# Attention results kept in feature order through memory, with their reciprocals spread over rows and multiplied in the projection

## The chip, the cores and the metric

The kernel runs on one core of one Trainium2 chip. The metric is the device time of one execution in microseconds. Three executions of the kernel before were timed: 3926.06, 3929.29 and 3931.80 us, median 3929.29.

## The reference

A transformer block with conditioning, followed by a rotation in a 64-dimensional basis. B = 2 sequences of T = 2048 tokens, D = 576 features, H = 16 heads of HD = 36, everything in float32:

```
ada = silu(cond) @ w_ada + b_ada            # six vectors of 576 for each sequence
q, k, v = split((modulate(ln(x)) @ w_qkv + b_qkv))
a = softmax(q @ k.T / sqrt(36)) @ v         # 16 heads x 2 sequences
x = x + gate_a * (a @ w_proj + b_proj)
h = gelu(modulate(ln(x)) @ w_fc1 + b_fc1) @ w_fc2 + b_fc2
x = x + gate_f * h
U = qr(P).Q;  R = expm(skew(silu(cond) @ W.T + b))
out = x + ((x @ U) @ R - x @ U) @ U.T
```

## The kernel before

The program is a sequence of stages, each a block of its own on all engines, with a barrier between them: setup (conditioning vectors, the expm), qkv, attention, projection, mlp. Float32 products are made from a high and a low part in float32r, so that a product costs three matmuls (`split_passes`).

**Attention** goes through 32 heads (16 heads of 2 sequences), each in 8 phases. In a phase TensorE makes 8 half blocks of transposed scores (L964, `scoresT`), and between them 8 blocks of scores of a later head from which VectorE takes the row maxima (L984 and L1112, through four shared PSUM banks). ScalarE makes exponentials of the scores (L918), and TensorE then makes the weighted sums of the phase before (L976), into one PSUM bank `av`. The values carry a column of ones, so rows 0 to 35 of the sum are the head's result in feature order and row 36 is the sum of the exponentials; the same again from row 64 for the next 512 tokens. ScalarE evacuates `av` into `outT` twice a head, one half of 1024 queries each (L910, in front of the exponentials of phases 1 and 5). What goes through the shared banks, and in which phase, is set by `agenda` (L738) from small tables; `OUT_AT` (L723) puts the four transposes of an evacuated half (`out_half`, L991) behind the scores of phases 1 and 5. VectorE reads the transposed half from the bank, takes reciprocals of the sums (L1133), multiplies (L1140) and gives the bank back. The SP queue, which carries out its issues in order, stores a head's result once a head as [tokens, features] (L839), beside the loads of q and k stacks (L821), the row of maxima (L827), the values (L834), and the splitting of the weights to come (L846, L855). Behind the last head the sign and rotation matrices are finished in a short tail on TensorE and VectorE (L1042 to L1182).

**Projection** goes through 8 blocks of 512 tokens, the middle six in a hardware loop. Per block: load the attention result as tokens (`attn_tok`, L1251) and x (`x_resid`, L1255); 20 transposes into five PSUM banks (L1364, `trans_ps<-attn_tok`); high parts by ScalarE (L1312) and low parts by VectorE (L1448), both from the banks; 70 matmuls for five columns of the result (L1402); gating by ScalarE (L1321, `projT`); transposes back to tokens (L1417, L1424); VectorE adds the residual (L1488, L1490) and takes statistics (L1495, L1499); transposes of the new x (L1364, `trans_ps<-x_resid`), which go to memory as `x2T`; the normalised x (L1466) is transposed (L1364, `trans_ps<-x_norm_c`) in the middle of the next block's matmuls, in front of column 3, modulated (L1330), split in high and low parts (L1473, L1477) and stored for the mlp (L1259, L1260, L1267). The attention transposes of the next block stand behind a block's last matmul, in front of its own transposes back. VectorE's order in a block is: normalise the block before, low parts of the next block's attention result, residual, statistics. The first block also waits for the biases (`bias_in`), which are issued behind the attention result and the projection weights.

## Time and profile before

| | |
|---|---|
| profiled execution, own time | 3937.2 us |
| its span, first to last instruction | 3935.5 us |
| median of three timed executions | 3929.29 us |
| TensorE matmul busy | 3744.5 us (95%) |
| TensorE weight load busy | 2443.6 us (62%) |
| VectorE busy | 2084.7 us (53%) |
| ScalarE busy | 1417.9 us (36%) |
| mean granted TensorE clock | 0.968 of full speed |
| DMA | 307224 packets, 375.97 MB, 96 GB/s in the mean; 184067 packets under 512 B |

Matmuls overlap in time, so a busy TensorE is not one at its peak. In the rows below, "idle before" or a bracket behind a row is how long that engine stood still ahead of the instruction, and who ended it. PE is TensorE's matmul, PEld its weight load, DVE VectorE, ACT ScalarE, SPq the SP queue's issue of a DMA. Attention lies at about 590 to 2621 us, the projection at 2621 to 2890 us.

### The profile page before, as it was taken

The numbers are of one execution on the slowest core, as the hardware profiler recorded it, in microseconds if no ns is written. First come the engines' busy times: TensorE is split into PE (matmuls) and PEld (weight loads), VectorE is DVE, ScalarE is ACT, GpSimd is POOL, SyncE is SP. The second block draws the span as 40 slices with busy tenths as digits, with TensorE's granted clock in tenths as the row PEclk, the third lists the DMA queues.
The fourth block names the chain that finished last, engine by engine and source line by source line (L and its number), as shares of the span: only waits on it lengthen the run. The fifth ranks groups of instructions, "written<-read, shape, count | busy, mean of one in ns | idle before, by whom it ended". The sixth has DMA issues, their size and how long they took to land. (4 is left out here: it accounts for less than half of the span.)

```text
span 3935.5 us, 46079 instructions
## 1 busy us (share of the span) xinstructions
PE 3744.5 (95%) x16886; PEld 2443.6 (62%) x16886; DVE 2084.7 (53%) x4372; ACT 1417.9 (36%) x2612; POOL 95.1 (2%) x81
## 2 busy tenths in 40 slices
PE   5799989999999999999999999979969999999998
PEld 2688855555555555555555555447757877788775
DVE  4455557676767676766767676515522222222322
ACT  1122204555555555555555555534411111111111
POOL 0000000000000000000000000000000000000000
PEclk8899978999999999999999999989989999999998
DMA  5344441232222223122222323045663343433432
GB/s 171 100 145 145 145 129 24 49 72 56 64 43 54 69 50 71 31 66 66 54 46 51 72 50 69 7 140 193 215 221 113 110 133 121 134 124 104 139 96 78
DMA packets 307224, 375.97 MB, mean 96 GB/s; under 512 B 184067, under 2 KB 194307, under 8 KB 293350
## 3 DMA queue, kind: packets, MB, share of 16 engines
q1 hardware_dynamic: 306782, 373.59, 33.1%
q8 instruction: 106, 1.74, 0.2%
q14 instruction: 72, 0.59, 0.1%
q10 hardware_dynamic: 264, 0.05, 0.0%
HBM read 252.94 MB, written 119.33 MB: 95 GB/s over the span
## 5 line engine op out<-in xcount | busy, mean ns | idle before, releaser
L1112 DVE TENSOR_REDUCE max_parts<-shared 128x1 f32<-128x512 f32 x2048 | 1247.5, 682 | 555.3 <-PE shared L984 555.2
L918 ACT ACTIVATE probs<-scoresT 128x512 f32<-128x512 f32 x2048 | 1056.9, 605 | 784.9 <-PE scoresT L964 772.1
L976 PE MATMUL av<-probs,v_stat 128*64 128x512 f32 x4096 | 935.1, 598 | 0.0
L964 PE MATMUL scoresT<-q_stack,k_stack 110*128 110x512 f32 x2048 | 839.0, 412 | 1.9 <-ACT probs L918 1.8
L984 PE MATMUL shared<-k_stack,q_stack 108*128 108x512 f32 x2048 | 796.7, 416 | 2.2 <-DVE basis_step L1100 1.9
L976 PEld LDWEIGHTS av<-probs,v_stat 128*64 128x64 f32 x4096 | 271.4, 136 | 493.6 <-issue 388.4
L964 PEld LDWEIGHTS scoresT<-q_stack,k_stack 110*128 110x128 f32 x2048 | 387.3, 190 | 281.7 <-issue 206.1
L984 PEld LDWEIGHTS shared<-k_stack,q_stack 108*128 108x128 f32 x2048 | 395.4, 193 | 151.8 <-DVE max_parts L1112 75.8
L1811 DVE CAST hid_hi<-hid 128x512 fp32r<-128x512 f32 x144 | 62.9, 437 | 720.5 <-ACT hid L1653 720.5
L1779 PE MATMUL acc<-hid_hi,w_ring 128*128 128x512 f32 x1296 | 418.1, 394 | 11.7 <-DMA w_ring<-w_lo_scratch 9.4
L1653 ACT ACTIVATE hid<-hid_ps,b_fc 128x512 f32<-128x512 f32 x144 | 99.2, 689 | 840.4 <-PE hid_ps L1711 840.4
L1711 PE MATMUL hid_ps<-mlp_x_hi,w_hi 128*128 (+1 forms) x720 | 280.9, 390 | 28.2 <-DMA mlp_x_lo<-xs_lo_scratch 28.2
L1779 PEld LDWEIGHTS acc<-hid_hi,w_ring 128*128 128x128 f32 x1296 | 244.2, 188 | 67.5 <-DMA w_ring<-w_lo_scratch 12.2
L1779 PE MATMUL acc<-hid_lo,w_ring 128*128 128x512 f32 (+1 forms) x720 | 282.6, 392 | 0.0
L1711 PE MATMUL hid_ps<-mlp_x_lo,w_hi 128*128 (+1 forms) x720 | 281.5, 391 | 0.0
L1711 PE MATMUL hid_ps<-mlp_x_hi,w_lo 128*128 (+1 forms) x576 | 225.1, 391 | 0.0
L1711 PEld LDWEIGHTS hid_ps<-mlp_x_hi,w_hi 128*128 128x128 f32 x720 | 135.6, 188 | 64.7 <-issue 28.7
L1711 PEld LDWEIGHTS hid_ps<-mlp_x_lo,w_hi 128*128 128x128 f32 x720 | 135.6, 188 | 30.0
L591 PE MATMUL qk<-x_modT_hi,wqkv_hi 128*128 128x512 f32 x360 | 147.5, 410 | 0.0
L1779 PEld LDWEIGHTS acc<-hid_lo,w_ring 128*128 128x128 f32 (+1 forms) x720 | 127.9, 178 | 27.6
L591 PE MATMUL qk<-x_modT_lo,wqkv_hi 128*128 128x512 f32 x360 | 142.3, 395 | 0.0
L1711 PEld LDWEIGHTS hid_ps<-mlp_x_hi,w_lo 128*128 128x128 f32 x576 | 108.4, 188 | 22.9
(252 smaller groups left out, 2987.9 us busy)
## 6 DMA issues: line engine op xcount, KB each, us to landing
w_ring<-w_hi_scratch SPq DMA_DIRECT2D x144, 288.0 KB, 2.7
w_ring<-w_lo_scratch SPq DMA_DIRECT2D x144, 256.0 KB, 3.3
q_stack<-q_hi_scratch SPq DMA_DIRECT2D x64, 288.0 KB
k_stack<-k_hi_scratch SPq DMA_DIRECT2D x64, 288.0 KB
x_blk<-in_x SPq DMA_DIRECT2D x9, 1152.0 KB, 6.8
w_part<-in_L_cond_w_fc SPq DMA_DIRECT2D x32, 324.0 KB, 4.5
w_hi_scratch<-w_part_hi SPq DMA_DIRECT2D x32, 324.0 KB, 5.6
w_lo_scratch<-w_part_lo SPq DMA_DIRECT2D x32, 324.0 KB, 5.2
```

Of the source, the lines that this page charges most:

```text
L591: last = pe.matmul(qk[m % RING][:, :], w, xx, start=(n == 0), stop=(n == len(passes) - 1))
L918: act.activation(pr[i % RING][:, x * 512:(x + 1) * 512], sc[(2 * i + x) % SCORES][:, :], ACT.Exp, scale=SCALE).then_inc(exp_done, 1)
L964: pe.matmul(sc[i % SCORES][:, :], k[u][0:STK + 2, m * P:(m + 1) * P], q[u][0:STK + 2, x * 512:(x + 1) * 512], start=True, stop=True).then_ ...
L976: last = pe.matmul(av[x * VW:(x + 1) * VW, :], vst[n % 2][:, m, :], pr[i % RING][:, x * 512:(x + 1) * 512], start=(m == 0), stop=(m == KT ...
L984: pe.matmul(bk[:, :], q[u][0:STK, qt * P:(qt + 1) * P], k[u][0:STK, kc * MAXW:(kc + 1) * MAXW], start=True, stop=True).then_inc(use_done, 1)
L1112: dve.tensor_reduce(mxp[:, qt, kc:kc + 1], bk[:, :], op=ALU.max, axis=AX.X).then_inc(use_free, 1)
L1653: act.activation(hb[:, f % 2, :], hp[f % HR][:, :], ACT.Gelu_apprx_tanh, bias=b1[:, f:f + 1]).then_inc(s["g_ready"], 1)
L1711: last = pe.matmul(hp[f % HR][:, :], w, xx, start=(x == 0), stop=(x == len(passes) - 1))
L1779: last = pe.matmul(acc[0:r, m, :], w2[:, f % WR, c0:c0 + r], xx[:, f % 2, :], start=(f == 0 and x == 0), stop=(f == FT - 1 and x == len(pa ...
L1811: dve.tensor_copy(hh[:, f % 2, :], hb[:, f % 2, :]).then_inc(s["hh_ready"], 1)
```

## The change

**In attention** the halves are no longer transposed and normalised. Each evacuated half goes to memory as it is, in feature order: for each 512 queries the 36 result rows into `attnT` and the row of sums into `sums`, four DMAs a half. Once a head the SP queue loads the sums of the head before as 128 x 16, VectorE takes 2048 reciprocals in one instruction behind its last item of the head, and the SP queue stores them. ScalarE's evacuation now waits for the stores of the same half of the head before.

**In the projection** a block's attention result is loaded in feature order straight into five chunks, with double buffers; 22 further loads put each head's reciprocals on all rows of its features (a row of 512 values read 36 times or fewer, wherever a head or a chunk of 128 ends). VectorE multiplies the two, in front of the residual, ScalarE takes the high parts from SBUF, and VectorE makes the low parts behind the residual instead of ahead of it. The block's first column of matmuls waits chunk by chunk for the low parts. The loads of a block are issued two blocks ahead. The 20 attention transposes of each block are gone. The hardware loops of four engines are written out.

In attention on TensorE, at the end of phase 5 of the first head (`shared` is a bank of scores for maxima, `scoresT` the transposed scores, `av` the weighted sums), before:

```order
L984 MATMUL shared<-k_stack,q_stack 128x512
L964 MATMUL scoresT<-q_stack,k_stack 128x512
L994 MATMUL shared<-ident,outT 128x128 x4
L976 MATMUL av<-probs,v_stat 64x512 x8
L964 MATMUL scoresT<-q_stack,k_stack 128x512
```

and after, at the same place:

```order
L1002 MATMUL shared<-k_stack,q_stack 128x512
L982 MATMUL scoresT<-q_stack,k_stack 128x512
L994 MATMUL av<-probs,v_stat 64x512 x8
L982 MATMUL scoresT<-q_stack,k_stack 128x512
L1002 MATMUL shared<-k_stack,q_stack 128x512
```

The four transposes between the last scores and the weighted sums are gone (L994 is another line in the two kernels).

In the projection on VectorE, the rest of the first block behind its own low parts, before:

```order
L1448 TENSOR_TENSOR attnT_lo<-trans_ps,attnT_hi 128x512 x4
L1448 TENSOR_TENSOR attnT_lo<-trans_ps,attnT_hi 64x512
L1488 TENSOR_TENSOR x_resid<-trans_ps,x_resid 128x512 x4
L1490 TENSOR_TENSOR x_resid<-trans_ps,x_resid 128x4x64
L1495 BN_STATS st_c<-x_resid 128x6 x8
L1499 BN_AGGR mv_c<-st_c 128x2 x4
```

and after:

```order
L1446 TENSOR_TENSOR attnT_in<-attnT_in,recip_rows 128x512 x5
L1493 TENSOR_TENSOR x_resid<-trans_ps,x_resid 128x512 x4
L1495 TENSOR_TENSOR x_resid<-trans_ps,x_resid 128x4x64
L1452 TENSOR_TENSOR attnT_lo<-attnT_in,attnT_hi 128x512 x4
L1452 TENSOR_TENSOR attnT_lo<-attnT_in,attnT_hi 64x512
L1502 BN_STATS st_c<-x_resid 128x6 x8
L1505 BN_AGGR mv_c<-st_c 128x2 x4
```

Five multiplications stand where the low parts stood, and the low parts have moved behind the residual.

On the SP queue, from the start of the projection stage, before:

```order
L1251 DMA attn_tok<-attn_scratch 128x4x576
L1252 DMA attn_tok<-attn_scratch 128x4x64
L1189 DMA wp_hi<-wp_hi_scratch 128x4x576
L1190 DMA wp_hi<-wp_hi_scratch 64x576
L1191 DMA wp_hi<-wp_lo_scratch 64x576
L1193 DMA wp_lo<-wp_lo_scratch 128x4x576
L85 DMA b_proj<-in_L_cond_b_proj 128x4x1
```

and after, the start and the end of the first block's loads:

```order
L1265 DMA attnT_in<-attnT_scratch 128x4x512
L1267 DMA attnT_in<-attnT_scratch 64x512 x2
L1270 DMA recip_rows<-recips_scratch 36x512 x3
L1270 DMA recip_rows<-recips_scratch 20x512
L1270 DMA recip_rows<-recips_scratch 16x512
...
L1270 DMA recip_rows<-recips_scratch 28x512
L1270 DMA recip_rows<-recips_scratch 36x512
L1189 DMA wp_hi<-wp_hi_scratch 128x4x576
L1190 DMA wp_hi<-wp_hi_scratch 64x576
```

25 loads stand ahead of the projection's weights and biases where two stood.

```diff
-OUT_AT = {1: 1, 5: 0}
...
+            def store(n, qb):
+                sp.wait_ge(oT_ready, n * NQB + qb + 1)
+                for x in range(2):
+                    cols = slice(qb * QB + x * 512, qb * QB + (x + 1) * 512)
+                    sp.dma_start(g["attnT"][n * HD:(n + 1) * HD, cols], oT[qb][x * VW:x * VW + HD, :]).then_inc(out_st[qb], 16)
+                    sp.dma_start(g["sums"][n:n + 1, cols], oT[qb][x * VW + HD:x * VW + HD + 1, :]).then_inc(out_st[qb], 16)
+            def load_sums(n):
+                for qb in range(NQB):
+                    sp.wait_ge(out_st[qb], 64 * (n + 1))
+                if n > 1:
+                    sp.wait_ge(recips_out, 16 * (n - 1))
+                sp.dma_start(sums[:, n % 2, :], g["sums"][n].rearrange("(p j) -> p j", p=P)).then_inc(sums_in, 16)
+            def store_recips(n):
+                sp.wait_ge(recips_ready, n + 1)
+                sp.dma_start(g["recips"][n].rearrange("(p j) -> p j", p=P), recips[:, n % 2, :]).then_inc(recips_out, 16)
...
             for n in range(NH):
                 if n:
-                    store(n - 1)
+                    store(n - 1, 1)
                     if n + 1 < NH:
                         load_values(n + 1)
                 if n % 2:
                     store_weights(n // 2)
                     if n + 1 < NH:
                         load_weights(n // 2 + 1)
+                store(n, 0)
+                if n:
+                    load_sums(n - 1)
                 if n + 1 < NH:
                     max_row(n + 1)
+                if n:
+                    store_recips(n - 1)
                 if n + STACKS < NH:
                     load_stacks(n + STACKS)
-            store(NH - 1)
-            for u in range(2):
-                sp.wait_ge(out_st[u], 16 * NH // 2)
+            store(NH - 1, 1)
+            load_sums(NH - 1)
+            store_recips(NH - 1)
+            sp.wait_ge(recips_out, 16 * NH)
             sp.wait_ge(w_out, 96 * SPLITS)
...
+                if n:
+                    act.wait_ge(out_st[qb], 64 * n)
                 act.activation(oT[qb][:, :], av[:, :], ACT.Copy).then_inc(oT_ready, 1)
...
-            def out_half(n, qb, bk):
-                pe.wait_ge(oT_ready, n * NQB + qb + 1)
-                for t in range(4):
-                    last = pe.transpose(bk[:, t * P:(t + 1) * P], oT[qb][:, t * P:(t + 1) * P], ident[:, :])
-                last.then_inc(use_done, 1)
...
-            def normalise(n, qb, bk):
-                ps = bk[:, :].rearrange("p (t x c) -> p x t c", x=2, c=VW)
-                dve.reciprocal(rc[:, :, :], ps[:, :, :, HD]).then_inc(rc_done, 1)
-                dve.wait_ge(rc_done, n * NQB + qb + 1)
-                if qb == 0 and n > 1:
-                    dve.wait_ge(out_st[n % 2], 16 * (n // 2))
-                o = ob[n % 2][:, qb * 8:(qb + 1) * 8, :].rearrange("p (x t) d -> p x t d", x=2)
-                for x in range(2):
-                    last = dve.tensor_tensor(o[:, x], ps[:, x, :, 0:HD],
-                                             rc[:, x, :].rearrange("p (t a) -> p t a", a=1).broadcast_to([P, 4, HD]), ALU.mult)
-                last.then_inc(ob_ready, 1)
-                dve.wait_ge(ob_ready, n * NQB + qb + 1)
-                dve.sem_inc(use_free, 1)
+            def reciprocals(n):
+                dve.wait_ge(sums_in, 16 * (n + 1))
+                if n > 1:
+                    dve.wait_ge(recips_out, 16 * (n - 1))
+                dve.reciprocal(recips[:, n % 2, :], sums[:, n % 2, :]).then_inc(recips_ready, 1)
...
-            from_bank("out", NH - 1, 1)
+                    if n and p == PHASES - 1:
+                        reciprocals(n - 1)
+            reciprocals(NH - 1)
...
+def head_rows():
+    cuts = sorted(set(range(0, D, HD)) | set(range(0, D, P)) | {D})
+    once = [(f // P, f % P, f % P + e - f, f // HD) for f, e in zip(cuts, cuts[1:])]
+    return once + [(c, p0 + rows(c), p1 + rows(c), h) for c, p0, p1, h in once if c == KC - 1]
+HEAD_ROWS = head_rows()
+IN_PARTS = 3 + len(HEAD_ROWS)
...
             def load_attention(it):
-                src = av[bass.ds(it, 1)].rearrange("a p t d -> p (a t) d")
-                sp.dma_start(oi[:, :, 0:D], src).then_inc(s["o_in"], 16)
-                sp.dma_start(oi[:, :, D:KC * P], src[:, :, full * P:D]).then_inc(s["o_in"], 16)
+                r0, cols = it // BPB * D, slice(it % BPB * BLK, it % BPB * BLK + BLK)
+                u = it % 2
+                sp.dma_start(oi[:, u, 0:full, :], g["attnT"][r0:r0 + full * P, cols].rearrange("(c p) n -> p c n", p=P)).then_inc(o_in[u], 16)
+                for p0 in (0, tail):
+                    sp.dma_start(oi[p0:p0 + tail, u, full, :], g["attnT"][r0 + full * P:r0 + D, cols]).then_inc(o_in[u], 16)
+                for c, p0, p1, h in HEAD_ROWS:
+                    of = g["recips"][it // BPB * H + h:it // BPB * H + h + 1, cols]
+                    sp.dma_start(rb[p0:p1, u, c, :], bass.AP(tensor=of.tensor, offset=of.offset, ap=[[0, p1 - p0], [1, BLK]])
+                                 ).then_inc(o_in[u], 16)
...
                 if nxt:
-                    s.wait(sp, "o_tr", it * KC + KC)
-                    load_attention(it + 1)
+                    if it + 2 < NBLK:
+                        s.wait(sp, "o_lo", it * KC + KC)
+                        load_attention(it + 2)
...
-                    s.wait(act, "o_tr", it * KC + c + 1)
-                    act.activation(oh[:, c, :], tp[c][:, :], ACT.Copy).then_inc(s["o_hi"], 1)
+                    s.wait(act, "o_norm", it * KC + c + 1)
+                    act.activation(oh[:, c, :], oi[:, it % 2, c, :], ACT.Copy).then_inc(s["o_hi"], 1)
...
+                        if m == 0 and n % 3 == 0:
+                            s.wait(pe, "o_lo", it * KC + n // 3 + 1)
                         last = pe.matmul(hp[m % HR][0:r, :], w, xx, start=(n == 0), stop=(n == len(passes) - 1))
                     last.then_inc(s["p_done"], 1)
-                if nxt:
-                    if prev:
-                        attention_transposes(it + 1)
-                    else:
-                        first_transposes(it + 1)
                 s.wait(pe, "p_ready", it * KC + KC)
                 for t in range(TPB):
-                    if nxt:
-                        s.wait(pe, "o_lo", it * KC + KC + t + 1)
-                    else:
+                    if prev:
                         s.wait(pe, "xm_ready", it * KC - KC + t + 1)
                     for c in range(full):
                         last = pe.transpose(tp[t][:, c * P:(c + 1) * P], pT[:, c, t * P:(t + 1) * P], ident[:, :])
                     last.then_inc(s["b_done"], 1)
...
+            def attention_scaled(it):
+                u = it % 2
+                dve.wait_ge(o_in[u], IN_PARTS * 16 * (it // 2 + 1))
+                for c in range(KC):
+                    dve.tensor_tensor(oi[:, u, c, :], oi[:, u, c, :], rb[:, u, c, :], ALU.mult).then_inc(s["o_norm"], 1)
...
                 if nxt:
-                    attention_lo(it + 1)
+                    attention_scaled(it + 1)
...
+                if nxt:
+                    attention_lo(it + 1)
...
-            with dve.Fori(0, NBLK - 2) as i:
+            for i in range(NBLK - 2):
```

## Rows read from the trace of the kernel before

**Rows 1.** Busy time by window (us, busy of each engine, PEclk, DMA share, GB/s):
```profile
613.00:2614.00 2001.00, 1997.46 (x8643) 1052.10 (x8643) 1347.50 (x2757) 1086.10 (x2108) 71.20 (x30) 1.00 0.23 53
2784.00:2812.00 28.00, 25.82 (x152) 21.02 (x152) 16.76 (x38) 12.79 (x21) 0.00 (x0) 1.00 0.62 220
2812.00:2841.00 29.00, 27.09 (x150) 22.03 (x148) 16.17 (x37) 13.04 (x21) 0.00 (x0) 0.94 0.59 211
2622.00:2636.00 14.00, 4.37 (x20) 4.13 (x20) 0.87 (x2) 2.99 (x5) 0.00 (x0) 0.62 0.99 307
```

**Rows 2.** Timeline of TensorE in one head (start us, us, engine, line, operation):
```profile
1300.97 3.65 PE L976 MATMUL av<-probs,v_stat 128*64 128x512 f32 x16
1308.47 0.66 PE L994 MATMUL shared<-ident,outT 128*128 128x128 f32 x4
1309.06 3.65 PE L976 MATMUL av<-probs,v_stat 128*64 128x512 f32 x16
...
1324.71 3.65 PE L976 MATMUL av<-probs,v_stat 128*64 128x512 f32 x16
1332.26 3.65 PE L976 MATMUL av<-probs,v_stat 128*64 128x512 f32 x16
```

**Rows 3.** Timeline of one projection block in the middle, engine by engine:
```profile
2755.95 2.40 PE L1364 MATMUL trans_ps<-ident,x_resid 128*128 128x128 f32 x20 [2.07 <-DVE x_resid L1490]
2767.74 2.34 PE L1364 MATMUL trans_ps<-ident,x_norm_c 128*128 128x128 f32 x20
...
2778.83 2.36 PE L1417 MATMUL trans_ps<-ident,projT 128*128 128x128 f32 x16
2781.12 0.66 PE L1424 MATMUL trans_ps<-ident,projT 128*128 128x128 f32 x4
2783.85 0.87 PE L1364 MATMUL trans_ps<-ident,x_resid 128*128 128x128 f32 x6 [2.07 <-DVE x_resid L1490]
...
2772.67 3.10 DVE L1477 TENSOR_TENSOR x_modT_lo_c<-x_modT_c,x_modT_hi_c 128x512 fp32r<-128x512 f32 x5
...
2780.99 2.47 DVE L1488 TENSOR_TENSOR x_resid<-trans_ps,x_resid 128x512 f32<-128x512 f32 x4
2783.39 0.41 DVE L1490 TENSOR_TENSOR x_resid<-trans_ps,x_resid 128x256 f32<-128x256 f32 x1
...
2776.71 0.77 ACT L1321 ACTIVATE projT<-proj_ps,gated_bias,modv 64x512 f32<-64x512 f32 x1 [2.45 <-PE proj_ps L1402]
```

**Rows 4.** Timeline, first and seventh start of the transposes of x_resid:
```profile
2669.16 1.09 PE L1364 MATMUL trans_ps<-ident,x_resid 128*128 128x128 f32 x8 [1.39 <-DVE x_resid L1490]
...
2841.27 0.98 PE L1364 MATMUL trans_ps<-ident,x_resid 128*128 128x128 f32 x7 [2.06 <-DVE x_resid L1490]
```

**Rows 5.** Timeline from the last evacuation of attention into the projection's second block:
```profile
2613.00 0.60 ACT L910 ACTIVATE outT<-av 128x512 f32<-128x512 f32 x1 [6.15 <-PE av L976]
...
2615.20 0.39 SPq L839 DMA_DIRECT2D attn_scratch<-out_tok  x1
...
2621.06 0.20 DVE L1182 COPY URI<-scoresT 64x64 f32<-64x64 f32 x1
2621.68 0.39 SPq L1251 DMA_DIRECT2D attn_tok<-attn_scratch  x1
...
2636.42 0.16 DVE L1455 TENSOR_TENSOR gated_bias<-modv,b_proj 128x4 f32<-128x4 f32 x1 [13.49 <-DMA b_fc<-in_L_cond_b_fc]
...
2640.16 0.76 PE L1402 MATMUL proj_ps<-attnT_hi,wp_hi 128*128 128x512 f32 x1 [7.95 <-issue]
...
2661.52 3.51 PE L1364 MATMUL trans_ps<-ident,attn_tok 128*128 128x128 f32 x20 [2.65 <-DMA attn_tok<-attn_scratch]
```

**Rows 6.** Single lines of the SP queue (ns of one issue, min/median/max) and a landing:
```profile
L821 SPq DMA_DIRECT2D q_stack<-q_hi_scratch x64: 318/360/378, 546.1 to 2422.5; - x64
...
L1267 SPq DMA_DIRECT2D xs_hi_scratch<-x_modT_hi_c x8: 1225/1239/1362, 2690.5 to 2882.5; - x8
...
L827 SPq DMA_DIRECT2D q_stack<-neg_maxT x64: 503/552/1387, 603.7 to 2537.4; - x64
...
DMA to landing us min/median/max: 1.8/1.9/3.3
```

More of the change, by code:

```diff
@@ L1351, in _ @@
             iteration(0, False, True)
-            with act.Fori(0, NBLK - 2) as i:
+            for i in range(NBLK - 2):
                 iteration(i + 1, True, True)
@@ L1365, in transposes @@
                 last.then_inc(s[done], 1)
-            def attention_transposes(it):
-                s.wait(pe, "o_in", 32 * it + 32)
-                for c in range(KC):
-                    s.wait(pe, "xm_ready", (it - 2) * KC + c + 1)
-                    transposes(oi, c, P, "o_tr")
             def norm_transposes(it):
@@ L1431, in _ @@
             iteration(0, False, True)
-            with pe.Fori(0, NBLK - 2) as i:
+            for i in range(NBLK - 2):
                 iteration(i + 1, True, True)
@@ L1502, in _ @@
             iteration(0, False, True)
-            with dve.Fori(0, NBLK - 2) as i:
+            for i in range(NBLK - 2):
                 iteration(i + 1, True, True)
```

47 lines of the change are left out of this document (14 added, 33 removed).

## The prediction, written before the changed kernel was run

> **What bounds the kernel now.** I read the stretches by window first, then the order of time inside one attention head and inside one projection block, then the seam between the two stages, and last the DMA queue's own rows.
>
> The windows [rows 1] show the attention stage: TensorE busy 1997.46 of 2001 us at full clock, VectorE 1347.50, ScalarE 1086.10, DMA share 0.23. Whatever leaves TensorE there leaves the span; whatever leaves the others does not. Inside a head, a group of scores and row maxima and a group of weighted sums alternate. Two groups of weighted sums with nothing but those between them start 1324.71 and 1332.26, 7.55 us apart; with the four output transposes between them they start 1300.97 and 1309.06, 8.09 us apart, and the transposes stand directly in front of the second [rows 2]. By the code there are 32 heads with two such groups of four each, 64 in all.
>
> The projection is less plain. A block in the middle takes 2755.95 to 2783.85 = 27.9 us from one start of the transposes of x_resid to the next; the row shows them waiting 2.07 us for VectorE's residual add (L1490) [rows 3]. So at that place VectorE ends last, and before it (2767.74 to 2781.78, norm transposes to the last projT transpose) TensorE hardly stops. The whole run of six such intervals is 2669.16 to 2841.27 = 172.1 us, 28.7 each [rows 4]: one at full clock takes 27.9, others lose a little to a clock of 0.94 over their window [rows 1].
>
> At the seam [rows 5] everything is a chain: last evacuation ends 2613.60, VectorE's last normalisation hands to the store at 2615.20, the basis tail on TensorE and VectorE ends 2621.26, the first projection load is issued 2621.68, the biases (issued last of ten) are there at 2636.42, the first matmul runs 2640.16.
>
> **Attention, part by part.** Removed: 64 groups of four transposes on TensorE, 64 reciprocals and 128 multiplications on VectorE. 63 groups stand inside the loop and one behind it. Price: 8.09 - 7.55 = 0.54 us each, 63 x 0.54 = 34.0 us [rows 2]. The VectorE work goes for nothing, because VectorE is idle a third of the stage. Bounds: nothing, if the 0.54 us belongs to something else in these groups (rival C), and 63 x 0.59 = 37 us, from the transposes' start to the next weighted sum. I take 34.0.
>
> Added there, on the queues: per head four result stores (36 x 512 and 1 x 512, twice), one load of sums, one store of reciprocals, in place of one store of 288 KB. The queue issues 36-row transfers in 0.36 us [rows 6] and issues only some fifteen things a head. ScalarE's evacuation now also waits for the stores of one head earlier, issued a whole head (2001 / 32 = 62.5 us) before; nothing is late behind it. VectorE waits once a head for the sums behind its last row maximum; the load of them is issued behind the stores of the middle evacuation (nearly three groups, over 20 us, earlier) against a landing of 1.9 us for a small transfer [rows 6]. Cost nothing; if that cover failed, the next head's maxima and TensorE behind them would wait.
>
> **The seam.** The last stores leave at 2613.6 (four issues, about 1.8 us), land 1.9 us after the last (the 8 KB transfer's landing, at most 3.3), the sums load takes as long again, the reciprocal 0.2, and only then VectorE goes on to the basis tail, which took 2615.20 to 2621.26 = 6.1 us. So the first projection load is issued between 2626.0 (1.9 each) and 2629 (3.3 each), not 2621.68. I take 2626.7, 5 us later.
>
> From that issue to the biases it was 14.7 us. Now 25 loads stand ahead instead of 2: three of attnT, 22 of reciprocal rows. If the DMA engines limit (share 0.99 at 307 GB/s in that stretch, rows 1), the 22 loads, 640 rows x 2 KB = 1.3 MB, add 4.3 us. If the queue's issue limits, 23 x 0.45 (between the 0.36 and 0.55 us of rows 6) to 0.6 us add 10.3 to 13.8. I take 8, since part of today's issue time is waiting for the full engines: biases at 2626.7 + 14.7 + 8 = 2649.4. Behind them VectorE does 0.6 us of gated biases, five multiplications of 128x512 (3.1 us, as the five low parts of x_modT, rows 3) and the first low part (0.7): first matmul at 2653.8, 13.6 us later. Bounds +9.2 and +21.8.
>
> Block 0 gives back some: 2640.16 to 2669.16 is 29.0 us. Its matmuls end 2.65 us before 2661.52, at 2658.87, so take 18.7. Then today come a DMA wait, 20 transposes, the low parts and the residual. After the change: 0.9 us until the last column is gated, 2.95 us for the projT transposes (2778.83 to 2781.78), 0.5 for the last add: 23.1 us, 5.9 less. The second block's loads are in by then. Seam and block 0 together: +13.6 - 5.9 = **+7.7** (bounds +3.3 and +15.9).
>
> **A block in the middle.** Let S be the start of the norm transposes (2767.74). VectorE is through the low parts of x_modT at S + 8.0. New there: five multiplications, 3.1 us (between the 0.43 us casts, 2.1 us for five, and 3.5 at 0.69 each with no overlap). Then the residual adds, 2.8 us (2780.99 to 2783.80), which no longer stand behind the low parts of attention. So the next x_resid transposes start at S + 8.0 + 3.1 + 2.8 + 0.1 = S + 14.0. TensorE's own path: last column gated at S + 9.7 (2777.48), projT transposes 2.95, last add: S + 13.2. VectorE ends last, by 0.8. From there to the next S it was 2755.95 to 2767.74 = 11.8. Block: 25.8 instead of 27.9, 2.1 us less; the 2.35 us of attention transposes are gone, but 0.1 + 0.9 us until the gate, and 0.8 for VectorE, come out from behind them. Six intervals: **-12.6** (bounds 6 x -1.7 and 6 x -2.9). The last block has no next one, nothing changes in it.
>
> The low parts of attention now run beside the x_resid transposes, 0.6 us a chunk against 0.68 us of TensorE per chunk in the first column: hidden. Statistics move back by 3.1 us: x_norm_c would be ready 9.5 us after the residual, TensorE wants it at 11.8. If that cover of 2.3 us were gone, each microsecond counts six times. Loads for block n+2 go out a whole block early. The queue has 25 + 1 + 5 + 2 issues a block: 25 x 0.45 + 4.7 = 16 us of 25.8, with 1.24 for the one slow store of rows 6 and about 0.5 for each of the other seven. Unrolled loops cost nothing: attention is written out and TensorE does not stop for it.
>
> **Sum.** -34.0 + 7.7 - 12.6 = -38.9 us. Against the profiled execution, 3937.2 us (span 3935.5): 3898.3. The median of the runs shown is 3929.3, 7.9 below it; the difference applied there gives **3890 us**. Its own range is 3878 to 3902.
>
> **Rivals.** A: *the transfers eat the projection's gain.* A block moves 28 x 220 GB/s = 6.2 MB now; with the reciprocal rows 7.4 MB in 25.8 us, 287 GB/s; the DMA share rises from 0.62 to 0.81 [rows 1], and bursts at a share of 1 delay x_resid or the stores' buffers. For: 307 GB/s at 0.99 is close. Against: the tightest transfer, x_resid, is issued first and has about 13 us (from x_norm_c at S - 2.3 to the adds at S + 11.1). Price: the six intervals stay at 28.7 and the seam at its upper bound, -34.0 + 15.9 = -18 us, 3911 us. The Trainium skill (DMA: Bandwidth & Descriptors, "Why a DMA increments its semaphore by 16") says that a transfer runs on the largest number of engines up to 16 that divides its slowest dimension, 12 for 36 rows; by that an estimate puts 53 of the 640 rows on the first engine instead of 40, and a share of about 0.86 there. No row here shows single engines.
>
> B, the other side: *the SP queue becomes the bound.* The 22 small loads stand in one in-order queue ahead of the block's stores. One 64-row store, third in a row, takes 1.24 us to issue every time (L1267, rows 6). At 1.24 each the queue needs 25 x 1.24 + 4.7 = 35.7 us a block, 7.8 more than 27.9, x 6 = +47; the seam becomes 2626.7 + 14.7 + 23 x 1.24 + 4.4 = 2674.3, 34.1 later, less block 0's 5.9 = +28; sum -34 + 47 + 28 = +41, on the median 3970 us. With p us per issue the sum is -34 + 23 p - 0.3 + 6 x (25 p + 4.7 - 27.9) = 173 p - 173.5: it decides from p = 1.0. Against: 36-row transfers of four times the bytes take 0.36, one behind the other. The Trainium skill (same page, "Bandwidth") warns that transfers under 64 KB are dominated by their descriptors and gives a fixed cost near 2 us; were that serial, an estimate is 50 us a block; the trace's small transfers are issued at 0.36 to 0.55 us while each takes 1.9 to land, so they overlap, and it speaks for B only weakly.
>
> C: *the 0.54 us is the evacuation's, not the transposes'.* The groups with transposes are also the ones in which ScalarE evacuates. Then attention gains nothing: +7.7 - 12.6 = -5, 3924 us. Against: in rows 2 the transposes occupy exactly that slot.
>
> **Numbers.** Forecast 0.70, A 0.20, B 0.05, C 0.05. 0.2% (8 us) is about what can be told from no change: faster 0.90 (forecast, A), same 0.05 (C), slower 0.05 (B). The range 3878 to 3914 holds the forecast's own range and A.
>
> **What would show it.** Groups of weighted sums in attention spaced 7.55 us where now 8.09, a head 1.1 us shorter; the first projection load 5 us after where the evacuation puts it now; first matmul about 40 us behind the last evacuation instead of 26.6; x_resid intervals of 25.8 us with the wait put down to VectorE. Wrong would be: intervals above 28, queue issues of reciprocal rows near 1 us, or TensorE waiting for attnT_lo or x_norm_c.

## The result, and the profile after

The changed kernel took 3921.07 us (median of seven runs, 3913.14 to 3930.07), the kernel before 3931.52 us beside it (seven runs, 3926.06 to 3933.11). The ratio is 0.9973, with a 95% interval of 0.9960 to 0.9986: faster by some 10 us, where 39 were forecast, and outside the range of 3878 to 3914. Taken again later, in twelve runs, it was 3914.68 us against 3929.84 (0.9965, 0.9951 to 0.9978). The profiled execution took 3921.07 us, its span is 3919.3.

Busy time by window of the changed kernel, in the columns of [rows 1]: the attention loop, the seam, two projection blocks, and 7 us in the middle of attention.

```profile
612.00:2608.00 1996.00, 1974.63 (x8365) 1020.70 (x8361) 1357.98 (x2588) 1085.68 (x2097) 71.41 (x30) 1.00 0.21 54
2622.00:2640.00 18.00, 0.00 (x0) 0.00 (x0) 0.00 (x0) 0.00 (x0) 0.00 (x0) 0.50 0.96 259
2697.00:2722.50 25.50, 22.99 (x130) 18.75 (x130) 19.53 (x44) 12.98 (x21) 0.00 (x0) 1.00 0.97 319
2722.50:2748.00 25.50, 23.01 (x130) 18.75 (x130) 19.52 (x44) 12.98 (x21) 0.00 (x0) 1.00 0.92 311
1192.00:1199.00 7.00, 6.20 (x20) 2.94 (x22) 4.93 (x9) 2.39 (x4) 0.11 (x1) 0.76 0.00 0
```

The first row has the whole puzzle. 252 transposes are gone from attention and it is as long as before, since TensorE now stands idle in it for 21 us; in [rows 1] it stood idle for 3.5. Cut by events, the spans stand like this (us; the third column is experiment e1 below):

| stretch | before | after | e1 |
|---|---|---|---|
| start to the first weighted sum | 619.0 | 611.3 | 617.8 |
| attention loop, first to last weighted sum | 1994.0 | 1996.6 | 1960.1 |
| end of it to the first projection load | 8.7 | 12.7 | 12.6 |
| first load to first matmul | 18.5 | 27.9 | 26.8 |
| first matmul to first transposes of x_resid | 29.0 | 23.5 | 23.0 |
| six intervals between blocks | 172.1 | 152.9 | 155.2 |
| the rest | 1094.2 | 1094.4 | 1091.7 |

The first line is the same code in all kernels and varied from 607.8 to 623.0 us over the runs; 7.7 us of the 16.2 between the two spans are such chance.

What stands against TensorE in attention, by groups (busy us and mean ns, then the idle time before them), of the changed kernel:

```profile
L994 PE MATMUL av<-probs,v_stat 128*64 128x512 f32 x4094 | 940.0, 601 | 0.0
L1002 PE MATMUL shared<-k_stack,q_stack 108*128 108x512 f32 x1952 | 748.5, 404 | 19.1 <-DVE max_parts L1121 19.1
```

The scores for the row maxima wait 19.1 us for VectorE to take maxima and free a bank, though by the windows VectorE is idle a third of the time. The groups of weighted sums say where. Phases 1 and 5 are as forecast (7.55 us from start to start). In odd heads another group is too long, the one behind the elimination step, which `LU_AT` puts at the end of phase 2:

```profile
1177.22 3.65 PE L994 MATMUL av<-probs,v_stat 128*64 128x512 f32 x16
1185.30 3.65 PE L994 MATMUL av<-probs,v_stat 128*64 128x512 f32 x16
1196.12 4.07 PE L994 MATMUL av<-probs,v_stat 128*64 128x512 f32 x16
1204.09 3.65 PE L994 MATMUL av<-probs,v_stat 128*64 128x512 f32 x16
```

1177.22 to 1185.30, with the step's own matmuls, is 8.08 us as before. 1185.30 to 1196.12 is 10.82 us, where the same group of the head took 7.56 in the kernel before. It is the same in all 15 heads in which weights are split, 8.73 to 10.82 us. VectorE there, and then GpSimd, same kernel:

```profile
1187.15 0.15 DVE L1105 SCALAR_TENSOR_TENSOR lu_pivot<-lu_pivot,basis_X 1x1 f32<-1x1 f32 x1
1187.33 0.15 DVE L1107 RECIPROCAL lu_pivot<-lu_pivot 1x1 f32<-1x1 f32 x1
1187.52 1.19 DVE L1108 TENSOR_SCALAR basis_stepT<-basis_X,lu_pivot 1x63 f32<-1x63 f32 x1
1188.74 3.41 DVE L1109 TENSOR_SCALAR basis_step<-basis_X,lu_pivot 1x63 f32<-1x63 f32 x1
1192.08 3.06 DVE L1121 TENSOR_REDUCE max_parts<-shared 128x1 f32<-128x512 f32 x5
```

```profile
1187.27 1.40 POOL L913 CAST w_part_hi<-w_part 128x1458 fp32r<-128x1458 f32 x1 [122.50 <-DMA w_part<-in_L_cond_w_proj]
1188.74 3.36 POOL L915 TENSOR_TENSOR w_part_lo<-w_part,w_part_hi 128x1458 fp32r<-128x1458 f32 x1
```

A scaling of 63 values on one partition takes 3.41 us. It starts with GpSimd's subtraction and ends 0.05 us behind it; the one before it ends with GpSimd's cast. Over all 65 steps the trace before has at most 242 ns, the trace after 3274 (minimum, median, maximum in ns; a row of each):

```profile
L1099 DVE TENSOR_SCALAR basis_stepT<-basis_X,lu_pivot x65: 240/241/242, 560.5 to 2604.2; 1x63 f32<-1x63 f32 x65
```

```profile
L1108 DVE TENSOR_SCALAR basis_stepT<-basis_X,lu_pivot x65: 241/241/3274, 552.4 to 2599.1; 1x63 f32<-1x63 f32 x65
```

Why do they meet now? The SP queue says it. The same head before (evacuation of its last half starting at 1179.21) and after (1173.38):

```profile
1185.45 0.40 SPq L839 DMA_DIRECT2D attn_scratch<-out_tok  x1
1185.89 1.05 SPq L834 DMA_DIRECT2D v_stat<-value_scratch  x1
1187.04 2.31 SPq L855 DMA_DIRECT2D w_hi_scratch<-w_part_hi  x1
```

```profile
1174.96 0.26 SPq L837 DMA_DIRECT2D sums_scratch<-outT  x1
1175.26 0.39 SPq L830 DMA_DIRECT2D v_stat<-value_scratch  x1
1175.75 2.34 SPq L865 DMA_DIRECT2D w_hi_scratch<-w_part_hi  x1
```

Before, the store at the head of the queue waited for VectorE's normalised tokens, and the weights behind it with it: they left 7.8 us behind the start of the evacuation. After, the store waits for ScalarE's evacuation alone, and they leave 2.4 us behind it. What follows them through the queue, the load of the next weights, comes as much earlier, and so GpSimd: 13.9 us behind the evacuation instead of 19.8. There VectorE is at the elimination step.

The five maxima at 1192.08 show the rest of the chain. They stood behind the scaling. TensorE had filled the four shared banks and stopped:

```profile
1192.80 0.50 PE L1002 MATMUL shared<-k_stack,q_stack 108*128 108x512 f32 x1 [1.76 <-DVE max_parts L1121]
```

After the stop the granted clock was 0.76 over the window of 1192 to 1199 (last row of the windows above), with matmuls of 0.63 us for 0.40. Five such dips stand in the attention of the profile after, each behind a stop of 1.25 to 2.03 us; ten other stops there, of 0.55 to 1.84 us, have none behind them. The profile before has no stop of 0.5 us there and no dip.

### The profile page after: what moved, and what is told of

It reads as the page before. It is cut to its first block and busy times, and to the rows that moved or that the text cites. A ratio compares the mean times of both kernels' runs of the same rounds, so it can differ in the third digit from the quotient of the medians.

```text
span 3919.3 us, 44990 instructions
## 1 busy us (share of the span) xinstructions
PE 3691.5 (94%) x16470; PEld 2389.9 (61%) x16470; DVE 2124.2 (54%) x4252; ACT 1423.3 (36%) x2612; POOL 94.8 (2%) x81
## 5 line engine op out<-in xcount | busy, mean ns | idle before, releaser
L994 PE MATMUL av<-probs,v_stat 128*64 128x512 f32 x4096 | 940.4, 601 | 0.0
L994 PEld LDWEIGHTS av<-probs,v_stat 128*64 128x64 f32 x4096 | 272.3, 137 | 511.4 <-issue 409.6
```

The costliest lines, as they stand in the source:

```text
L994: last = pe.matmul(av[x * VW:(x + 1) * VW, :], vst[n % 2][:, m, :], pr[i % RING][:, x * 512:(x + 1) * 512], start=(m == 0), stop=(m == KT ...
```

## The experiments

Theory P: GpSimd's weight split, put some 6 us earlier by the shorter wait in the SP queue, lands on VectorE's elimination step and holds it; without that the change brings its 34 us in attention. Rival R: the added transfers, or the absence of the output slots, cost TensorE the same time in another way.

**e1: the split put back.** In odd heads the SP queue waits for the first weighted sums before it stores the weights.

```
                 if n % 2:
+                    sp.wait_ge(av_done, n * SLOTS + GROUPS[0])
                     store_weights(n // 2)
```

> Edit of the changed kernel: in odd heads the SP queue waits for the first four weighted sums of the head (some 8 us) before it stores and loads weight parts, so GpSimd's split of the weights starts about 20 us behind the evacuation, as in the kernel before, not 13. Theory P (GpSimd's split collides in time with VectorE's elimination step, whose two scalings took up to 3274 and 3407 ns against 241, and TensorE waits behind it in 15 heads): all scalings at 241 ns, heads at 61.7 us throughout, about 30 us off attention plus 1.2 us for each dip of the clock that goes with the stalls; median 3884 to 3892. Rival Q (the many small stores and loads of the odd heads slow the row maxima by their traffic or by the queue, whatever GpSimd does): stalls stay in group 3 of odd heads, median within 5 us of 3921. Rival R (the 34 us was never there): median 3921.

Measured: 3888.22 us (3883.56 to 3892.38) against 3926.62, ratio 0.9899 (0.9881 to 0.9916). GpSimd's cast now starts 16.1 to 17.9 us behind the evacuation, behind the elimination step, and no scaling takes more than 244 ns. The attention loop took 1960.1 us, 33.9 less than before. Its groups, in the columns used for after:

```profile
L995 PE MATMUL av<-probs,v_stat 128*64 128x512 f32 x4096 | 935.1, 598 | 0.0
L1003 PE MATMUL shared<-k_stack,q_stack 108*128 108x512 f32 x1952 | 741.4, 400 | 0.0
```

The wait for the maxima is gone, 19.1 to 0.0, and so are the slower matmuls: 4.9 + 7.1 in these groups and 2.0 in the scores. That is 33.1 of the 36.5 us between the two loops; the other 3.4 I didn't trace.

**e2: the step moved instead of the split.** `LU_AT = {1: 0, 7: 1}` for `{2: 0, 7: 1}`, nothing else.

> Edit of the changed kernel: one number, the elimination step of phase 2 moves to phase 1; queue, GpSimd and everything else as they are. Theory P: GpSimd's split now lies beside row maxima only, which read PSUM; scalings 241 ns, heads 61.7 us, median 3884 to 3892, as e1. Rival P2 (GpSimd slows every VectorE instruction that it meets, maxima too): the maxima under GpSimd's work get longer than 0.69 us or wait, stalls of group 3 stay in odd heads at least in part, gain under 15 us. Rival Q: no gain.

Measured: 3890.52 us, ratio 0.9902 (0.9884 to 0.9919), the loop 1959.0. GpSimd still starts its subtraction 13.4 to 15.7 us behind the evacuation, the scalings take at most 244 ns. Repeated as **e10** beside e9:

> The kernel of e2 once more, unaltered, on the same chip and at the same time as e9, as what e9 is set against: 3890 us (3886 to 3894). At the seam e7 and e8 are told apart from it as well: e7 (3892.0) is no different from it if it comes out at 3890, e8 (3883.3) is if its range stays clear of it.

It was 3892.43 us (3882.09 to 3892.76), ratio 0.9903.

**e11: the same move in the kernel before.**

> The kernel before with the elimination step moved from phase 2 to phase 1, and nothing else. Theory P: in the kernel before nothing holds the elimination step, so there is nothing for the move to give back, and the output transposes already stand in phase 1: no change, 3929 us (within 6), which says that e2's 30 us are what GpSimd's split took and not a gain that the move brings to any kernel. Rival: the move itself is worth tens of microseconds: 3900 us.

Measured: 3934.15 us, ratio 1.0010 (0.9998 to 1.0023). The move itself brings nothing; e2's gain is the changed kernel's own.

**e3 and e6: the split put on the step in the kernel before.** Both move the values' load and the weights' store and load of odd heads ahead of the wait for the tokens. e3 lets them go at the evacuation, e6 behind a group of scores. Shortened, with the wait of either kernel (each has only its own):

```
                 if n:
+                    if n % 2:
+                        sp.wait_ge(oT_ready, n * NQB)           # e3
+                        sp.wait_ge(sc_done, n * HALVES + 2 * GROUPS[0] + 6)   # e6
+                        load_values(n + 1); store_weights(n // 2); load_weights(n // 2 + 1)
                     store(n - 1)
```

> Edit of the kernel before: in odd heads the SP queue waits only for the evacuation and then loads the values and stores and loads weight parts, and stores the attention result behind that, so GpSimd's split starts 12 to 14 us behind the evacuation, as in the changed kernel. Nothing else of the change is in it. Theory P: the same long scalings and the same stalls appear in odd heads, +25 to +40 us, median 3956 to 3970. Rival Q (small stores and sums traffic of the change): no change against before, within 4 us. If it is the time at which the result is stored that matters, also no change.

e3 measured 3931.42 us, ratio 1.0011 (0.9999 to 1.0024): expected wrongly. The subtraction started 12.3 to 13.8 us behind the evacuation, ahead of the place. It held only one operation of the step, on a single value, `lu_pivot<-lu_pivot,basis_X`, for up to 2914 ns, and both scalings ran free. So the dose was smaller than meant, 1.2 to 2.8 us in a head, and most of it was covered (table under e12): the loop took 1996.4 us, 2.4 more than before.

> The kernel before, with only the order of the sync queue changed in odd heads: the weight store and the next weight load are issued some 14 us behind the evacuation of the head before (they hang on a group of scores), where the kernel before issues them some 21 us behind it and e3 some 12 us. Nothing of the output transposes, reciprocals or multiplications is moved. Theory P (GpSimd's weight split, 1.40 + 3.36 us, lands on the elimination step at the end of phase 2 and holds VectorE's two scalings until it ends): the scalings rise from some 0.25 us to up to 3.4 us in odd heads, phase 3 grows by about 1 us in the mean, 30 to 40 us in all, so the time is 3955 to 3970 us. Theory Q (the loss belongs to something that only the changed attention has, its more numerous transfers or its missing output slots): no change, 3931 us. If the split's low part comes 16 us or more behind the evacuation, the dose is missed again and the run tells nothing.

e6 measured 3962.41 us (3957.78 to 3965.68) against 3929.84, ratio 1.0076 (1.0058 to 1.0093): 32.6 us slower, by the order and the time of issues in the queue alone. The loop took 2027.8 us, 33.8 more than before, and the rows of after are all there:

```profile
L1102 DVE TENSOR_SCALAR basis_stepT<-basis_X,lu_pivot x65: 241/242/3278, 552.9 to 2630.8; 1x63 f32<-1x63 f32 x65
```

```profile
L987 PE MATMUL shared<-k_stack,q_stack 108*128 108x512 f32 x1954 | 749.7, 404 | 17.9 <-DVE max_parts L1115 17.9
```

Nothing of the change is in this kernel, so rival R falls for the main part of the loss.

**e12: another dose from GpSimd.** `pool.memset(wlo, 0.0)` in place of `pool.tensor_tensor(wlo, wraw, whi, ALU.subtract)`, the order unaltered. The weights' low parts are then zero, so the kernel leaves that part of the result out.

> The changed kernel, its order unaltered, with GpSimd's subtraction (3.36 us, two operands read and one written) replaced by a fill of the same tile with zeros, so the weights' low parts are zero: that part of the computation is changed. The fills of 128 x 1024 took 0.96 us, so this one should take about 1.3 us. Theory: GpSimd's pass holds VectorE's elimination step by its use of the memory; without it only the cast of 1.40 us is left to hold anything, no scaling takes 3 us, phase 3 falls from 5.35 us to 4.5 to 4.7 us in the mean and the time to 3886 to 3893 us. Rival: the time of the elimination step is lost to what the moved transfers do (weights and values that are loaded and stored in these phases), and GpSimd only stands beside it: 3915 to 3921 us as in e5. If a fill holds VectorE as well, the scalings that meet it rise to as much as 1.3 us, and the time lies 3 to 8 us above the lower figure.

Measured: 3893.21 us (3889.68 to 3895.50), ratio 0.9908 (0.9892 to 0.9925), the loop 1961.6. The fill took 1.31 us and held scalings for up to 1345 ns. The transfers are those of after, so it is GpSimd's subtraction, and not the traffic that moved with it, that cost the time. Head by head, with e3, this gives the cover, counted as what the pivot and the two scalings took beyond their 147, 241 and 241 ns, against the group of weighted sums behind them (7.55 us undisturbed):

| extra time of the three | heads | group behind |
|---|---|---|
| e12, up to 1.8 us | 10 | 7.55 to 7.59 |
| e3, 1.2 to 1.6 us | 10 | 7.55 to 7.57 |
| e3, 1.9 to 2.8 us | 5 | 7.72, 7.82, 8.08, 8.55, 8.61 |
| e12, 2.0 to 2.1 us | 5 | 7.56, 7.56, 7.57, 7.86, 7.96 |
| after, 2.9 to 3.4 us | 5 | 8.73 to 9.22 |
| after, 3.5 to 4.4 us | 10 | 9.38 to 10.82 |

The four shared banks cover 1.7 us. e3's five longer groups are longer by the extra time less 1.7 us; in e12 three heads at 2.0 to 2.1 us lost nothing. In after ten of the fifteen groups are longer by the extra time less 1.7 us, to 0.03 us, and the other five by more; added up, 31.1 of the 36.5 us. In after the three operations took 54 us more than undisturbed, in e12 20, and e12's loop is 1.5 us longer than e1's.

**e4 and e5: the form of the scaling.** e4 writes both scalings as an operation on two tensors:

```
-dve.tensor_scalar(stepT, X2[...], pivot, -1.0, ALU.mult, ALU.mult)
+dve.scalar_tensor_tensor(out=stepT, in0=X2[...], scalar=pivot, in1=minus, op0=ALU.mult, op1=ALU.mult)
```

> Edit of the changed kernel: the two scalings of the elimination step are written with a second tensor operand (a row of -1) in place of a constant; times of queue, GpSimd and phases as they are, so that GpSimd's split still lies on them. In the trace of the changed kernel the step's small operations of that kind (L1105) and its reciprocal (L1107) ran at 0.15 us under GpSimd's cast, and only the scalings with a constant waited. Theory P in its narrow form (only VectorE's one-input SBUF to SBUF form is held by GpSimd): both stay under 0.4 us, no stalls, median 3884 to 3892. Rival P3 (any VectorE instruction on SBUF of that size is held while GpSimd works): scalings still up to 3.3 us, median 3921.

Measured: 3908.64 us, ratio 0.9957 (0.9943 to 0.9971); the step is held up to 3306 ns as before. That it was 12 us under after's first median needed a control:

> The changed kernel itself, unaltered, on the same chip and at the same time as the three below, so that they and e4 can be set against it. Expected by every theory: 3921 us again (3915 to 3925), 10 us under the kernel before; attention loop 1994 to 1998 us. If it comes out near 3909 instead, e4's 3909 was no gain of its two-input form; if it stays at 3921, e4's form was worth some 12 us though its elimination step was held as long.

The changed kernel itself measured 3914.68 us, ratio 0.9965 (0.9951 to 0.9978). That is just under the 3915 to 3925 us expected. The intervals overlap, and the attention loops took 1990.2 us in e4 and 1990.7 in e5, so e4 is no different from it: the form doesn't matter while GpSimd reads two operands. The expectation of e4 had taken from one head that `lu_pivot<-lu_pivot,basis_X` (L1105), which reads two tensors, runs free under the cast. In that head (1187.15 above) it had started ahead of the cast. In nine other heads of after the cast held it, for up to 1291 ns, and once the subtraction, for 3332.

**e7 and e8: the seam.** e7 is e2 with the biases issued ahead of the first projection loads; e8 is e2 with five wide loads for the 22. e8 moves the same bytes but spreads one row over each chunk of 128, so heads are scaled with rows that are not their own and its result is not the right one.

> The changed kernel with the elimination step one phase earlier (as in e2), and at the seam the loads of the biases issued ahead of the first loads of the projection, where they stand behind all 22 loads of reciprocals and the weights. Theory: the first matmul of the projection waits for the gated bias, and that for the biases, which are issued last; then the time from the first issue to the first matmul falls from 26.6 us to 21 to 24 us and the whole to 3884 to 3887 us against e2's 3890.5. Rival: the reciprocals or the first rows of the attention's result end last anyway, and each of the loads put in front makes them later: no change or 1 us more.

e7 measured 3891.97 us (3888.90 to 3902.96), ratio 0.9898. The first matmul came 25.3 us behind the first issue instead of 26.6, and now waited for the projection weights; what was put ahead made others late. In the first interval between blocks of the profiled execution, the slowest of the five, VectorE also waited for transfers:

```profile
2669.84 3.10 DVE L1446 TENSOR_TENSOR attnT_in<-attnT_in,recip_rows 128x512 f32<-128x512 f32 x5 [6.03 <-DMA recip_rows<-recips_scratch]
```

That interval took 34.65 us, where after has 25.48. No gain.

> The changed kernel with the elimination step one phase earlier (as in e2), and the 22 loads of reciprocal rows of a block replaced by five loads of 128 rows with the same bytes (each spread from one row of reciprocals, so the heads are scaled with rows that are not their own: that part of the computation is changed). If the issuing of 17 more loads is what the seam pays (0.37 us each), the time from the first issue to the first matmul falls by 4 to 6 us and the whole to 3885 us against e2's 3890.5; if the bytes set it, by 0 to 1 us. The intervals between blocks stay at 25.5 us by both, since VectorE ends last there.

e8 measured 3883.28 us (3879.36 to 3894.68), ratio 0.9885 (0.9865 to 0.9904), which overlaps e10's 0.9887 to 0.9918. From first issue to first matmul it was 28.7 us, no less than the 26.4 to 28.6 of the eight profiles that leave these loads alone. The queue of e8 there:

```profile
2582.00 3.49 SPq L1270 DMA_DIRECT2D recip_rows<-recips_scratch  x5
2592.70 2.87 SPq L86 DMA_DIRECT2D b_proj<-in_L_cond_b_proj  x1
2596.40 3.79 SPq L86 DMA_DIRECT2D b_fc<-in_L_cond_b_fc  x1
```

Seventeen issues fewer, and single ones of the rest took up to 3.79 us. The DMA engines are full there (a share of 1.02 in e8 from 2582 to 2600, 0.96 in after's second window). That the queue waits for them fits, but no run separates it.

**e9: VectorE's scaling out of the chain.** e2, with `attention_scaled(it + 1)` called behind the normalisation, where VectorE is idle 4.57 us, instead of in front of the residual.

> The changed kernel with the elimination step one phase earlier (as in e2), and in the projection VectorE's five multiplications by the reciprocals (3.08 us a block in the trace of after) moved from behind the low parts of x_mod, where they stand directly in front of the residual adds, to behind the normalisation, where VectorE is idle for 4.6 us. Theory: the interval of 25.48 us is set by VectorE's unbroken run between the normalisation's transposes and TensorE's next projection; without these 3.08 us in it the interval falls until TensorE's own 23.0 us or the handovers hold it, 23.0 to 24.0 us, so six or seven intervals give 9 to 17 us and the time is 3875 to 3881 us against e2's 3890.5. Rival: the transfers hold it (share 0.92 to 1.02 in these windows), and the scaling, asked for some 10 us earlier, waits for the reciprocal rows: 25.5 us as before or more, 3890 us or slower.

Measured: 3888.48 us (3879.15 to 3893.19), ratio 0.9893, against e10's 3892.43: within the error. My 23 to 24 us was wrong. The steady intervals are 25.08 us, 0.4 less than 25.48, and two rows of it show what holds them:

```profile
2695.22 2.40 PE L1384 MATMUL trans_ps<-ident,x_resid 128*128 128x128 f32 x20 [1.23 <-DVE x_resid L1497]
2707.03 2.35 PE L1384 MATMUL trans_ps<-ident,x_norm_c 128*128 128x128 f32 x20
```

The next x_resid transposes start at 2720.30, 13.3 us behind 2707.03, with VectorE done with its own work 2.5 us before the adds and waiting for TensorE's transposes of projT. A second path of nearly the same length stood behind the first. The rival of the expectation, that the scaling would wait for the reciprocals, came true in one block of the profiled execution:

```profile
2656.69 3.10 DVE L1446 TENSOR_TENSOR attnT_in<-attnT_in,recip_rows 128x512 f32<-128x512 f32 x5 [10.98 <-DMA recip_rows<-recips_scratch]
```

The first two intervals took 30.6 and 27.9 us there, and all six 158.8, against 153.0 in e10.

## Why the prediction was wrong, step by step

**The step that failed** is "Added there, on the queues: ... Cost nothing". It counted the issues that the change adds and asked who waits for them. It didn't ask what the removed wait let go earlier. The old store waited for VectorE's tokens, and the queue being in order, that wait set when the weights' store, their load and GpSimd's split ran. The code showed it (`store(n - 1)` ahead of `store_weights`), and a timeline of the three engines in an odd head would have shown only 4.2 to 5.3 us from the end of the elimination step to the start of GpSimd's split, less than the 5.9 us by which GpSimd then came earlier (13.9 us behind the evacuation for 19.8). "The VectorE work goes for nothing, because VectorE is idle a third of the stage" has the same flaw: an average says nothing of one instruction that is held while the banks fill. The cost was 36.5 us between the profiles of after and e1 (1996.6 and 1960.1), and 30.6 with e5's (1990.7), where two of the heads were held for 1.1 us only; e1 and e2 take it away, e6 puts it into the kernel before.

The other terms, each against the profile after:

- Attention, -34.0: **right in size, hidden in the result.** The groups with transposes went from 8.09 to 7.55 us; e1's loop is 33.9 shorter than before's. Rival C is out.
- First projection load, 5 us later: 4.0. The wait for the sums was in it as forecast: the load of them was issued at 2610.97 and the reciprocal ran at 2612.66.
- From there to the first matmul, 27.1 us forecast (14.7 + 8 + 4.4): 27.9. The rows of the seam, of after:

```profile
2607.90 0.60 ACT L928 ACTIVATE outT<-av 128x512 f32<-128x512 f32 x1 [6.14 <-PE av L994]
2620.52 0.38 SPq L1265 DMA_DIRECT2D attnT_in<-attnT_scratch  x1
2622.15 8.81 SPq L1270 DMA_DIRECT2D recip_rows<-recips_scratch  x22
2644.03 0.16 DVE L1459 TENSOR_TENSOR gated_bias<-modv,b_proj 128x4 f32<-128x4 f32 x1 [22.27 <-DMA b_fc<-in_L_cond_b_fc]
2648.45 0.76 PE L1410 MATMUL proj_ps<-attnT_hi,wp_hi 128*128 128x512 f32 x1 [29.81 <-DVE attnT_lo L1452]
```

  The first matmul is 39.95 us behind the last evacuation's end; 40.2 were forecast. They answer to [rows 5].
- Block 0, -5.9: -5.5. Seam and block 0 together +7.9, forecast +7.7.
- Middle blocks, -12.6: **too small, they gave -19.2.** The steps inside a block held. In the rows of after below, TensorE's and VectorE's, the low parts end 7.9 us behind S = 2709.25 (8.0 forecast), the multiplications take 3.08 (3.1), and the next x_resid transposes start at 2722.92, S + 13.7 (14.0):

```profile
2709.25 2.34 PE L1384 MATMUL trans_ps<-ident,x_norm_c 128*128 128x128 f32 x20
2722.92 1.75 PE L1384 MATMUL trans_ps<-ident,x_resid 128*128 128x128 f32 x14 [1.62 <-DVE x_resid L1495]
```

```profile
2714.04 3.09 DVE L1482 TENSOR_TENSOR x_modT_lo_c<-x_modT_c,x_modT_hi_c 128x512 fp32r<-128x512 f32 x5
2717.06 3.08 DVE L1446 TENSOR_TENSOR attnT_in<-attnT_in,recip_rows 128x512 f32<-128x512 f32 x5
2720.07 2.46 DVE L1493 TENSOR_TENSOR x_resid<-trans_ps,x_resid 128x512 f32<-128x512 f32 x4
2722.46 0.40 DVE L1495 TENSOR_TENSOR x_resid<-trans_ps,x_resid 128x256 f32<-128x256 f32 x1
```

  That makes 25.48 us instead of 25.8, six times 0.3. The larger part, 4.7 us, was in the base: the six intervals before averaged 28.7 and not 27.9 because some stood at 29.5 with the clock down [rows 1], and I let that loss stand. In after no interval shows it. Why not was not tested, and it isn't always so: in e1, e2, e4, e7 and e9 the first interval or two are long (26 to 35 us), and in after, e5, e8 and e12 none is. In four of the long ones VectorE first waited for a transfer (rival A below), and in e7 and e9 the granted clock of the next interval was 0.90. Over all profiles six intervals took 169.0 to 172.3 us with the old projection (four) and 152.8 to 164.7 with the new one (ten).
- "VectorE ends last, by 0.8": it ends last by 0.4. e9 took VectorE's part out and TensorE's path stood at S + 13.3, where S + 13.2 was forecast.
- Rival A: the DMA share rose to 0.92 to 0.97, more than the 0.81 worked out, at 311 to 319 GB/s. In this profile no interval suffered and x_resid came in time. The rival isn't out for all that: in the first interval VectorE waited for x_resid for 0.56 us in e1 and 1.23 in e2, whose projections are the same code, for the reciprocals 6.03 and then for x_resid 2.96 in e7, and for the reciprocals 10.98 in e9. It comes and goes: e10, the kernel of e2 once more, had a first interval of 25.61 us for e2's 26.80.
- Rival B: the 22 issues took 8.81 us, 0.40 each, under the 0.45 taken and far from the 1.0 at which it would have decided.

The sum of what was forecast was nearly the truth of another kernel: e1 is 38.4 us under the kernel before beside it, where 38.9 were forecast. Part of that is luck: between the two profiles, all that lies behind the first weighted sum is 47.1 us shorter in e1 and not 38.9, and the six intervals alone gave 4.3 us more than forecast. And it doesn't mend the prediction. The change as written moved something onto something else, and the range had no case for it: "slower" was given to a full queue alone. The nearest case is rival C, 3924 us and no gain in attention, by a reason that the groups of 7.55 us refute; rival A's 3911 supposed intervals of 28.7 us, and they were 25.48.

Both e1 and e2 beat the two kernels, by one line each: 3888.22 and 3890.52 us.

## What to carry to other kernels

When a change takes away a wait in an in-order queue, list what is issued behind that wait and follow each item to the engine that uses it: it all runs earlier by the wait's length, and one must look at what the engines do at that time. For work that GpSimd does on the side, mark its stretch in the timeline beside VectorE's short operations on the critical chain, and keep the two apart by an explicit wait rather than by what happens to stand ahead. An idle share of a third is no cover for one instruction: the cover is what the banks or buffers between it and the bound engine hold, here 1.7 us.

## What the hardware showed

**GpSimd holds VectorE, by kind of operation.** Two kinds of small operations on one partition were held until GpSimd's 128 x 1458 pass ended: scalings of 63 values (241 ns alone, up to 3407), in e4 the same on two tensors (272, up to 3306), in e3 a single value from two tensors (147, up to 2914). Four others were not: maxima and copies read from PSUM, the reciprocal of a single value, and operations on a single value with constants (142 ns, 140 to 144 under a pass). e12 tells two kinds apart, in two rows of VectorE and GpSimd's fill between 686.42 and 687.73:

```profile
686.60 0.15 DVE L1105 SCALAR_TENSOR_TENSOR lu_pivot<-lu_pivot,basis_X 1x1 f32<-1x1 f32 x1
686.97 0.81 DVE L1108 TENSOR_SCALAR basis_stepT<-basis_X,lu_pivot 1x63 f32<-1x63 f32 x1
```

The operation on two tensors runs through the fill in 0.15 us, the scaling of one tensor is held to its end. With the cast, which reads, the first kind is held too, here for 0.58 us, to the end of a cast from 809.16 to 810.56 in another head of e12:

```profile
809.98 0.58 DVE L1105 SCALAR_TENSOR_TENSOR lu_pivot<-lu_pivot,basis_X 1x1 f32<-1x1 f32 x1
```

The Trainium skill (SBUF — State Buffer, "Who interferes with whom") says that VectorE and GpSimd share one pair of ports as an exclusive lock, so that the later one blocks fully: a VectorE instruction with two inputs in SBUF against a GpSimd instruction that reads, and one in a two-port mode, which a scaling can enter, against any. The trace agrees in each of these cases, and adds that size is no excuse: 63 values or a single one wait as long as the pass lasts.

**Fewer and larger transfers did not help where the engines are full.** At the seam 22 transfers of 8 to 72 KB left at 0.40 us each, and the first matmul came 26.4 to 28.6 us behind the first load in the eight profiles that leave these loads alone. With five of 256 KB in their place (e8) later issues took up to 3.79 us each, and the first matmul came 28.7 us behind. So the number of issues isn't what is paid for there; that it is the bytes under way is the likelier reading, at a share of 0.96 to 1.02, and no run varied the bytes. The Trainium skill (DMA: Bandwidth & Descriptors, "Bandwidth") calls transfers under 64 KB dominated by their descriptors. Nine of the 22 are under that and thirteen are of 72 KB; in the projection they were among 311 to 319 GB/s with the block's others, and no run shows the small ones alone.
